# Attention over 257 keys: the last key's product as one full-width matmul, and the output projection issued one row later

## The chip, the cores and the metric

One NeuronCore of a Trainium2 chip runs the whole program. The metric is the device time of one execution in microseconds (us); less is better. The table below gives three such times. The trace comes from one more execution, taken by the hardware profiler.

## The reference, cut to what matters

```python
x = x + xattn(layernorm(x), ctx, ctx, Wq, bq, Wk, bk, Wv, bv, Wo, bo)   # x (64, 32, 128), ctx (64, 257, 128)
x = x + recurrent_cell(layernorm(x), ...)                               # 32 steps, state 4 x 32 x 32 for each batch
x = x + expert_mlp(layernorm(x), ...)                                   # 8 experts, one for each token
...
q, k, v = proj(query), proj(key), proj(value)           # 16 heads of 8
attn = softmax(q @ k.T / sqrt(8))                       # 32 queries by 257 keys
out = (attn @ v) @ Wo.T + bo
```

Everything is float32. The change lies in the first line, the cross attention of 64 batches. 257 keys are two chunks of 128 and one key more.

## The kernel before

Each engine has its own program, and semaphores tie them together. The attention is a software pipeline over 64 batches; one turn of it is called a row here (`row(b, pos, i)` on each engine). `per_group` writes rows 0 to 3 and 60 to 63 out and puts rows 4 to 59 into a hardware loop of 14 turns with four rows each, so `pos % 4` tells the place in a group of four batches.

A row of TensorE (PE) holds, in this order: `scores` of batch b+2 (L359: four matmuls with 32 partitions each, one for each group of four heads), `V` of batch b+2 (L346 twice and L348), `transposes` of the probabilities of batch b (L370, eight of 128x128), `av` of batch b-1, and `K` of batch b+4 (L330). In `av` the stationary operand of L386 is a 128x32 piece of `Vsb`, the output goes to 32 partitions of `bank[3]`; four head groups by two key chunks make eight such matmuls. The 257th key has a product of its own: GpSimd (POOL) forms `pv` = last row of V times the last key's probability (L766, `last_key`), and L389 adds it to `bank[3]` by a matmul of each head group's 128x32 piece of `pv` with the identity.

```python
for g in range(NG):
    last = mm(heads(g), pv[:, pos % 2, g, :], C("ident"), start=False, stop=True)
last.then_inc(av_mm, 1)
```

After each four batches, VectorE (DVE) takes the heads' own blocks out of `bank[3]` (`own_heads`, L920, in the row with `pos % 4 == 1`), POOL sums them in two additions (`sum_heads`, L773 and L775, in the same row, after `normalise` and `last_key`) into `osum`, PE multiplies by Wo (`out_projection`, L334) into the last quarter of `bank[2]`, and DVE adds the result to x (`add_attention`, L927), which raises `x1_ok`. PE reaches L334 inside `V` of the row with `pos % 4 == 2`, after V's wait for `k_sb` (ScalarE's copy of K out of `bank[2]`, L601) and a wait for `osum_ok`. What stands behind it on PE is the rest of that row.

`bank[2]` is shared: K's 257 columns, V's 384 columns and the projection's last 128 follow each other in it. `K` of the projection's row therefore waits for `x1_ok`. Other links that the change touches or that could come up behind it: `scores` waits for `ex_ok` (ScalarE's exponentials, L608, of the batch before), `last_key` waits for `av_mm` (two batches back, since `pv` has two buffers), `transposes` wait for `pn_ok` (POOL's `normalise`, L757).

After the attention come a layer norm, the features of the recurrent cell, 32 steps of it (DVE L1052, L1069, L1078, L1059; PE L452 and L466), and the routed expert layer.

Of the kernel before, what the change touches and what calls it, by code (L numbers as in the profile page):

```python
# [25 lines left out]
NG = H // HG  # L26
# [30 lines left out]
def build(nc, xT, ctxT, cst_d, w1_d, w2_d, out_d, sorted_d):  # L57
# [5 lines left out]
    with ExitStack() as ctx:  # L63
        def sb(name, shape, dtype=fp32):
            return ctx.enter_context(nc.sbuf_tensor(name, shape, dtype))

        def sem(name):
            return ctx.enter_context(nc.semaphore(name))

        bank = [ctx.enter_context(nc.psum_tensor(f"bank{i}", [128, 512], fp32)) for i in range(4)]  # L70
# [9 lines left out]
        def C(name):  # L80
            return cst[:, COL[name][0]:COL[name][1]]
# [11 lines left out]
        pv = sb("pv", [128, 2, NG, HG * DH])  # L93
# [89 lines left out]
        pt_even, pt_odd, av_mm, rinv_ok, pn_ok, pv_ok, own_ok, ohalf_ok, osum_ok, mask_ok = (  # L183
            sem(n) for n in ("pt_even", "pt_odd", "av_mm", "rinv_ok", "pn_ok", "pv_ok", "own_ok", "ohalf_ok", "osum_ok", "mask_ok"))
# [41 lines left out]
        def cols(c, w=CH):  # L226
            return slice(c * w, (c + 1) * w)
# [49 lines left out]
        def _(pe):  # L277
            mm, tr = nc.tensor.matmul, nc.tensor.transpose
# [43 lines left out]
            def K(b, pos, fours):  # L322
                pe.wait_ge(ctx_in[pos % 4], 16 * fours)
                if pos >= 1:
                    pe.wait_ge(v_sb, b if pos <= 2 else b - 1)
                if pos == 3:
                    pe.wait_ge(k_sb, b)
                if pos >= 8 and pos % 4 == 2:
                    pe.wait_ge(x1_ok, fours - 2)
                mm(bank[2][:, 0:S_CTX], C("wk"), ctxr[:, pos % 4, 0:S_CTX], start=True, stop=True).then_inc(k_mm, 1)  # L330

            def out_projection(n):
                pe.wait_ge(osum_ok, n)
                mm(bank[2][:, 3 * D:4 * D], C("wo"), osum[:, :, :].rearrange("p r q -> p (r q)"),  # L334
                   start=True, stop=True).then_inc(wo_mm, 1)

            def V(b, pos, fours_done):
                if pos >= NB - 2:
                    pe.wait_ge(k_sb, NB)
                    pe.wait_ge(v_sb, b)  # L340
                else:
                    pe.wait_ge(k_sb, b + 1 if pos <= 1 else b + 2)
                if fours_done is not None:
                    out_projection(fours_done)
                for c in range(NFULL):
                    mm(bank[2][:, c * D:(c + 1) * D], ctxr[:, pos % 4, c * KCH:(c + 1) * KCH], C("wv"),  # L346
                       start=True, stop=True)
                mm(bank[2][:, NFULL * D:(NFULL + 1) * D], ctxr[:, pos % 4, LAST:S_CTX].to_broadcast([128, KCH]), C("wv"),  # L348
                   start=True, stop=True).then_inc(v_mm, 1)

            def scores(b, pos):
                pe.wait_ge(k_sb, b + 1)
                pe.wait_ge(qbd_ok, b + 1)
                if pos >= 1:
                    pe.wait_ge(ex_ok, 2 * b)
                for half in range(2):
                    for g in (2 * half, 2 * half + 1):
                        r = slice(32 * g, 32 * g + 32)
                        last = mm(bank[4 + g][:, 0:S_CTX], qbd[r, pos % 2, :, :], Ksb[r, pos % 2, :], start=True, stop=True)  # L359
                    last.then_inc(sc_mm, 1)  # L360

            def transposes(b, pos, half):
                if half == 0:
                    pe.wait_ge(pn_ok, b + 1)
                if pos >= 1:
                    pe.wait_ge(pt_odd if half else pt_even, b)
                for g in range(2):
                    for c in range(NFULL):
                        k = g * NFULL + c
                        last = tr(bank[half][:, k * 128:(k + 1) * 128],  # L370
                                  P[:, pos % 4, 2 * half + g, c * KCH:(c + 1) * KCH], C("ident"))
                last.then_inc(pt_mm, 1)

            def av(b, pos, i):
                if pos >= 4 and pos % 4 == 0:
                    pe.wait_ge(own_ok, i)
                pe.wait_ge(pt_even, b + 1)
                pe.wait_ge(pt_odd, b + 1)
                pe.wait_ge(pv_ok, b + 1)

                def heads(g):
                    return bank[3][32 * g:32 * g + 32, pos % 4 * 128:pos % 4 * 128 + 128]

                for c in range(NFULL):
                    for g in range(NG):
                        mm(heads(g), Vsb[:, pos % 4, c, 32 * g:32 * g + 32], PT[:, pos % 2, g // 2, g % 2, c, :],  # L386
                           start=(c == 0), stop=False)
                for g in range(NG):
                    last = mm(heads(g), pv[:, pos % 2, g, :], C("ident"), start=False, stop=True)  # L389
                last.then_inc(av_mm, 1)  # L390

            def row(b, pos, i):
                if pos < NB - 2:
                    scores(b + 2, pos + 2)
                    if pos == 6:
                        pe.wait_ge(rest_in, 16)
                    V(b + 2, pos + 2, i if pos % 4 == 2 and pos > 2 else None)
                elif pos % 4 == 2:
                    pe.wait_ge(v_sb, NB)
                    out_projection(i)  # L400
                for half in range(2):
                    transposes(b, pos, half)
                if pos >= 1:
                    av(b - 1, pos - 1, i)
                if pos < NB - 4:
                    K(b + 4, pos + 4, i + 2)
# [114 lines left out]
            for c in range(NC):  # L521
                if c >= 2:
                    pe.wait_ge(tx_sb, c - 1)
                for k in range(4):
                    last = tr(bank[2 + c % 2][:, k * D:(k + 1) * D], xn[:, cols(4 * c + k, D)], C("ident"))
# [6 lines left out]
            for c in range(NC):  # L532
                if c >= 2:
                    pe.wait_ge(tx_sb, NC + c - 1)
                for k in range(4):
                    last = tr(bank[6 + c % 2][:, k * D:(k + 1) * D], x[:, cols(4 * c + k, D)], C("ident"))
# [326 lines left out]
        def _(dve):  # L863
# [31 lines left out]
            def maxes(b, pos, half):  # L895
                dve.wait_ge(sc_mm, 2 * b + half + 1)
                v.tensor_reduce(nmx[:, pos % 2, 2 * half:2 * half + 2], pair[half][:, :, 0:S_CTX], AX.X, ALU.max,  # L897
                                negate=True).then_inc(mx_ok, 1)

            def v_out(b, pos):  # L900
                dve.wait_ge(v_mm, b + 1)
                v.tensor_copy(Vsb[:, pos % 4, :, :].rearrange("k c d -> k (c d)"),  # L902
                              bank[2][:, 0:(NFULL + 1) * D]).then_inc(v_sb, 1)
# [5 lines left out]
            def inverse_sums(b, pos):  # L909
                dve.wait_ge(ex_ok, 2 * b + 2)  # L910
                if pos >= 2:
                    dve.wait_ge(pn_ok, b - 1)
                v.reciprocal(rinv[:, pos % 2, :], rsum[:, pos % 2, :]).then_inc(rinv_ok, 1)  # L913
# [3 lines left out]
            def own_heads(b, n):  # L917

                dve.wait_ge(av_mm, b + 1)
                v.scalar_tensor_tensor(avm[:, :].rearrange("p (r x) -> p r x", r=4),  # L920
                                       bank[3][:, :].rearrange("p (r x) -> p r x", r=4), C("bv"),
                                       hmask.rearrange("p h q -> p (h q)").unsqueeze(1).to_broadcast([D, 4, HG * T]),
                                       ALU.add, ALU.mult).then_inc(own_ok, 1)

            def add_attention(b, n):
                dve.wait_ge(wo_mm, n)
                v.scalar_tensor_tensor(x_tb[:, bass.ds(b - 3, 4), :], bank[2][:, 3 * D:4 * D].rearrange("p (r q) -> p r q", r=4),  # L927
                                       C("bo"), x_tb[:, bass.ds(b - 3, 4), :], ALU.add, ALU.add).then_inc(x1_ok, 1)

            def row(b, pos, i):  # L930
                if pos < NB - 1:
                    inverse_sums(b + 1, pos + 1)
                if pos % 4 == 1 and pos > 1:
                    own_heads(b - 2, i)
                if pos < NB - 2:
                    maxes(b + 2, pos + 2, 0)
                    maxes(b + 2, pos + 2, 1)
                    v_out(b + 2, pos + 2)
                if pos == 6:
                    dve.wait_ge(rest_in, 16)  # L940
                if pos % 4 == 2 and pos > 2:
                    add_attention(b - 3, i)
                pt_out(b, pos)

            dve.wait_ge(mask_ok, 1)
# [381 lines left out]
```

## Time and profile before

| | |
|---|---|
| three timed runs | 799.29, 800.26, 804.2 us; median 800.26 |
| the profiled execution's own time | 799.57 us |
| its span in the trace | 797.5 us |
| PE busy in the span | 651.3 us (82%) |
| DVE, POOL, ScalarE (ACT) busy | 603.9, 517.3, 411.6 us |
| attention loop | from about 45 to 279 us |

The span runs from the first to the last instruction that the trace holds; the profiled execution took 2.1 us more than its span. Each float32 matmul or weight load appears as two records. PE stands for matmuls, PEld for weight loads; the end of a matmul record is modelled, its start is not. "idle before <-releaser" is the time the engine stood still ahead of an instruction, and what ended it.

### The profile page before, as it was taken

How to read it: one execution, taken by the hardware profiler on the slowest of the kernel's cores; microseconds unless marked ns; L12 is line 12 of the kernel's file. 1: busy time of each engine (PE TensorE's matmuls, PEld its weight loads, DVE VectorE, ACT ScalarE, POOL GpSimd, SP SyncE). 2: the span in 40 equal slices, each digit the busy share in tenths (PEclk: the TensorE clock that was granted, in tenths of full speed). 3: DMA queues.
4: the chain of work that ended last, by engine and by line, in shares of the span. 5: the costliest groups of instructions: out<-in, count | busy, mean ns of one | idle time of the engine just before them, and what ended most of it. 6: DMA issues, size and time to landing. Idle time of an engine off the chain costs nothing.

```text
span 797.5 us, 18008 instructions
## 1 busy us (share of the span) xinstructions
PE 651.3 (82%) x6171; PEld 544.9 (68%) x6171; DVE 603.9 (76%) x1002; ACT 411.6 (52%) x1038; POOL 517.3 (65%) x417
## 2 busy tenths in 40 slices
PE   7799999999999979458777787777888777970796
PEld 5477677666667657358777777777777777770796
DVE  3476667666766655989999999999999999640574
ACT  2476777767776734324444444444444444420554
POOL 1367777777777741647788888888888886007244
PEclk9899999999999999778999999999999999965899
DMA  4011111111111590000000000000000000222331
GB/s 165 21 36 34 33 33 33 27 33 33 33 33 33 108 141 2 0 0 1 1 1 0 0 0 0 0 0 0 0 0 0 0 0 0 106 106 99 96 91 49
DMA packets 27045, 26.90 MB, mean 34 GB/s; under 512 B 5152, under 2 KB 25120, under 8 KB 26640
## 3 DMA queue, kind: packets, MB, share of 16 engines
q1 hardware_dynamic: 25520, 22.99, 11.8%
q0 software_dynamic: 1504, 3.62, 1.3%
q8 instruction: 13, 0.21, 0.1%
q14 instruction: 8, 0.07, 0.0%
HBM read 18.44 MB, written 8.17 MB: 33 GB/s over the span
## 4 chain that ended last, share of the span: by engine, by line
PE 42%; DVE 35%; issue 13%; POOL 5%; DVEq 2%; DMA 1%; ACT 1%; POOLq 0%; SPq 0%; ACTq 0%
DVE P L1052 9%; DVE pair L1069 8%; DVE pair L1078 7%; PE bank L370 7%; PE bank L346 5%; PE bank L386 5%; PE pair L359 4%; PE bank L330 4%; PE bank L452 3%; DVE S L1059 2%; POOL sorted_dram L853 2%; PE bank L389 2%; PE bank L348 2%; DVE dlt L1064 2%; POOL A L773 1%
## 5 line engine op out<-in xcount | busy, mean ns | idle before, releaser
L452 PE MATMUL bank<-P,cst 128*128 128x128 f32 x1024 | 153.6, 298 | 82.7 <-DVE P L1052 82.7
L452 PEld LDWEIGHTS bank<-P,cst 128*128 128x128 f32 x1024 | 132.5, 202 | 94.4 <-DVE P L1052 94.4
L820 POOL TENSOR_TENSOR A<-S,now 128x1024 f32<-128x1024 f32 x64 | 122.3, 1912 | 72.4 <-DVE S L1059 47.9
L829 POOL TENSOR_TENSOR QP<-S,now 128x1024 f32<-128x1024 f32 x64 | 150.4, 2370 | 1.3 <-PE bank L466 0.8
L608 ACT ACTIVATE rowf<-pair,nmx 128x257 f32<-128x257 f32 x256 | 118.0, 474 | 24.7 <-DVE nmx L897 24.7
L897 DVE TENSOR_REDUCE nmx<-pair 128x2 f32<-128x514 f32 x128 | 82.7, 687 | 62.3 <-PE pair L359 62.2
L757 POOL TENSOR_TENSOR rowf<-rowf,rinv 128x1028 f32<-128x1028 f32 x64 | 121.6, 1900 | 6.3 <-DVE rinv L913 6.3
L466 PE MATMUL bank<-QP,cst 128*128 128x128 f32 x1024 | 120.2, 273 | 2.0 <-POOL QP L829 1.4
L661 ACT ACTIVATE pair<-pair 128x1024 f32<-128x1024 f32 x64 | 64.6, 1009 | 106.0 <-DVE pair L1078 103.0
L466 PEld LDWEIGHTS bank<-QP,cst 128*128 128x128 f32 x1024 | 117.3, 188 | 2.3 <-POOL QP L829 1.6
L1059 DVE SCALAR_TENSOR_TENSOR S<-pair,wown,SP 128x1024 f32<-128x1024 f32 x64 | 82.0, 1281 | 2.9 <-ACT pair L661 1.1
L666 ACT ACTIVATE SP<-S,omw 128x1024 f32<-128x1024 f32 x64 | 73.1, 1144 | 15.0 <-DVE S L1059 15.0
L1069 DVE TENSOR_TENSOR pair<-dlt,bank 128x1024 f32<-128x1024 f32 x64 | 78.7, 1229 | 2.2
L1078 DVE TENSOR_TENSOR pair<-pair,A 128x1024 f32<-128x1024 f32 x64 | 78.5, 1227 | 1.1
L1052 DVE TENSOR_TENSOR P<-S,bank 128x1024 f32<-128x1024 f32 x64 | 77.6, 1213 | 0.1
L766 POOL TENSOR_TENSOR pv<-Vsb,rowf 128x128 f32<-128x128 f32 x64 | 25.9, 405 | 67.3 <-PE bank L389 67.1
L370 PE MATMUL bank<-cst,rowf 128*128 128x128 f32 x512 | 67.2, 275 | 0.0
L601 ACT ACTIVATE Ksb<-bank,cst 128x257 f32<-128x257 f32 x64 | 30.5, 476 | 59.6 <-PE bank L330 59.6
L370 PEld LDWEIGHTS bank<-cst,rowf 128*128 128x128 f32 x512 | 58.9, 143 | 0.2 <-issue 0.2
L608 ACT ACTIVATION_READ_ACCUMULATOR rowf<-pair,nmx 128x1 f32 x256 | 52.0, 203 | 0.0
L330 PE MATMUL bank<-ctxr,cst 128*128 128x257 f32 x128 | 45.6, 438 | 3.7 <-DVE Vsb L902 2.2
L346 PEld LDWEIGHTS bank<-cst,ctxr 128*128 128x128 f32 x256 | 33.8, 192 | 20.3 <-ACT Ksb L601 19.3
(170 smaller groups left out, 1078.6 us busy)
## 6 DMA issues: line engine op xcount, KB each, us to landing
ctxr<-in_ctxT_dram SPq DMA_DIRECT2D x64, 129.0 KB, 2.1
sorted_in<-sorted_dram SPq DMA_DIRECT2D x23, 129.0 KB, 2.0
sorted_dram<-cst SPq DMA_DIRECT2D x2, 1472.0 KB, 16.0
S<-in_w_dram SPq DMA_DIRECT2D x1, 2048.0 KB, 8.1
xcn<-in_w_dram SPq DMA_DIRECT2D x1, 2048.0 KB, 7.9
out_dram<-cst SPq DMA_DIRECT2D x1, 1472.0 KB, 15.7
cst<-in_cst_dram SPq DMA_DIRECT2D x1, 1343.0 KB, 8.2
x<-in_xT_dram SPq DMA_DIRECT2D x4, 256.0 KB, 4.9
```

Source lines behind the costliest of these rows:

```text
L370: last = tr(bank[half][:, k * 128:(k + 1) * 128], P[:, pos % 4, 2 * half + g, c * KCH:(c + 1) * KCH], C("ident"))
L452: last = mm(part, C("minus"), P1[:, g, :, m:m + 4], start=(m == 0), stop=(m == N_ST - 4))
L466: last = mm(bank[3][:, 0:4 * N_ST], C("ident"), QP[:, pos % 2, :, :, m:m + 2].rearrange("p g i j -> p (g i) j"), start=(m == 0), stop=(m = ...
L608: last = af(P[:, pos % 4, g, :], bank[4 + g][:, 0:S_CTX], ACT.Exp, bias=nmx[:, pos % 2, g:g + 1], accum_out=rsum[:, pos % 2, g:g + 1])
L757: pool.tensor_tensor(P[:, pos % 4, :, :], P[:, pos % 4, :, :], rinv[:, pos % 2, :].unsqueeze(2).to_broadcast([128, NG, S_CTX]), ALU.mult). ...
L820: pool.tensor_tensor(A[:, g, :, :], S[:, pos % 2, g, :, :], now[:, pos % 2, g, :].unsqueeze(2).to_broadcast([128, N_ST, N_ST]), ALU.mult). ...
L829: pool.tensor_tensor(QP[:, pos % 2, g, :, :], S[:, (pos + 1) % 2, g, :, :], now[:, pos % 2, 2:3, :].to_broadcast([128, N_ST, N_ST]), ALU.m ...
L897: v.tensor_reduce(nmx[:, pos % 2, 2 * half:2 * half + 2], pair[half][:, :, 0:S_CTX], AX.X, ALU.max, negate=True).then_inc(mx_ok, 1)
L1052: v.tensor_tensor(P1[:, g, :, :], S[:, pos % 2, g, :, :], key_rows(pos, g), ALU.mult).then_inc(p1_ok, 1)
L1059: v.scalar_tensor_tensor(flat(S[:, (pos + 1) % 2, g, :, :]), pair[g][:, :, :].rearrange("p a f -> p (a f)"), wown[:, bass.ds(t, 1), g], fl ...
L1069: v.tensor_tensor(pair[g][:, :, :].rearrange("p a (i j) -> p (a i) j", j=N_ST), dlt[:, g, :].unsqueeze(2).to_broadcast([128, N_ST, N_ST]), ...
L1078: v.tensor_tensor(psg, psg, A[:, g, :, :], ALU.add).then_inc(arg_ok, 1)
```

## The change

The last key's product becomes one matmul whose stationary operand is all 128 columns of `pv`, written over all 128 partitions of the same columns of `bank[3]`. The output projection moves from the row with `pos % 4 == 2` to the one with `pos % 4 == 3`, on PE and on DVE; the wait for `x1_ok` ahead of K and the one for `rest_in` move with it. POOL's and ACT's programs stay as they are.

```diff
@@ K
-                if pos >= 8 and pos % 4 == 2:
+                if pos >= 8 and pos % 4 == 3:
                     pe.wait_ge(x1_ok, fours - 2)
@@ av
-                for g in range(NG):
-                    last = mm(heads(g), pv[:, pos % 2, g, :], C("ident"), start=False, stop=True)
-                last.then_inc(av_mm, 1)
+                mm(bank[3][:, pos % 4 * 128:pos % 4 * 128 + 128], pv[:, pos % 2, :, :].rearrange("p g d -> p (g d)"), C("ident"),
+                   start=False, stop=True).then_inc(av_mm, 1)
@@ row of PE
-                    if pos == 6:
+                    if pos == 7:
                         pe.wait_ge(rest_in, 16)
-                    V(b + 2, pos + 2, i if pos % 4 == 2 and pos > 2 else None)
-                elif pos % 4 == 2:
+                    V(b + 2, pos + 2, i if pos % 4 == 3 and pos > 3 else None)
+                elif pos % 4 == 3:
                     pe.wait_ge(v_sb, NB)
                     out_projection(i)
@@ row of DVE
-                if pos == 6:
+                if pos == 7:
                     dve.wait_ge(rest_in, 16)
-                if pos % 4 == 2 and pos > 2:
-                    add_attention(b - 3, i)
+                if pos % 4 == 3 and pos > 3:
+                    add_attention(b - 4, i)
```

The last row of the loop (`pos % 4 == 3`) on PE, before; `osum` is the summed heads, `ctxr` the context, `pv` the last key's share:

```order
L359 MATMUL pair<-Ksb,qbd 128x257 [waits ex_ok]
L359 MATMUL pair<-Ksb,qbd 128x257 x3
L342 REGISTER_ALU
L346 MATMUL bank<-cst,ctxr 128x128 [waits k_sb]
L346 MATMUL bank<-cst,ctxr 128x128
L348 MATMUL bank<-cst,ctxr 128x128
L370 MATMUL bank<-cst,rowf 128x128 [waits pt_even,pn_ok]
...
L386 MATMUL bank<-rowf,Vsb 32x128 x7
L389 MATMUL bank<-cst,pv 32x128 x4
L330 MATMUL bank<-ctxr,cst 128x257 [waits v_sb,ctx_in3]
```

The same row on PE, now:

```order
L359 MATMUL pair<-Ksb,qbd 128x257 [waits ex_ok]
L359 MATMUL pair<-Ksb,qbd 128x257 x3
L342 REGISTER_ALU [waits rest_in]
L334 MATMUL bank<-osum,cst 128x128 [waits osum_ok,k_sb]
L346 MATMUL bank<-cst,ctxr 128x128 x2
L348 MATMUL bank<-cst,ctxr 128x128
L370 MATMUL bank<-cst,rowf 128x128 [waits pt_even,pn_ok]
...
L386 MATMUL bank<-rowf,Vsb 32x128 x7
L388 MATMUL bank<-cst,pv 128x128
L330 MATMUL bank<-ctxr,cst 128x257 [waits x1_ok,v_sb,ctx_in3]
```

The projection with its wait for `osum_ok` now stands here, K has the wait for `x1_ok`, and one matmul of 128 columns stands where four of 32 stood (in every row).

The last two rows of the loop on DVE, before; the addition to x is L927:

```order
L897 TENSOR_REDUCE nmx<-pair 128x2 [waits sc_mm]
L901 REGISTER_ALU
L902 COPY Vsb<-bank 128x384 [waits v_mm]
L927 ISA [waits wo_mm,rest_in]
L927 SCALAR_TENSOR_TENSOR x<-bank,cst,x 128x4x32
L907 COPY rowf<-bank 128x512 [waits pt_mm]
L913 RECIPROCAL rinv<-rsum 128x4 [waits pn_ok,ex_ok]
```

The last row of the loop on DVE, now (its lines have moved up by one, so the addition is L926):

```order
L896 TENSOR_REDUCE nmx<-pair 128x2 [waits sc_mm]
L900 REGISTER_ALU
L901 COPY Vsb<-bank 128x384 [waits v_mm]
L926 ISA [waits wo_mm,rest_in]
L926 SCALAR_TENSOR_TENSOR x<-bank,cst,x 128x4x32
L906 COPY rowf<-bank 128x512 [waits pt_mm]
L210 REGISTER_ALU
L210 COMPARE_AND_BRANCH
```

The addition keeps its place between the copy of V and the copy of the transposes, one row later.

## Rows read from the trace of the kernel before

**Rows 1.** Windows view, the attention loop: busy us of each engine, clock, DMA

```profile
57.00:300.00 243.00, 229.19 (x2844) 164.98 (x2844) 162.02 (x318) 165.44 (x569) 171.65 (x202) 1.00 0.24 48
```

**Rows 2.** Timeline of PE, two rows: start us, us, instruction, [idle before]

```profile
152.45 0.72 PE L359 MATMUL pair<-Ksb,qbd 32*128 32x257 f32 x8
153.17 0.71 PE L346 MATMUL bank<-cst,ctxr 128*128 128x128 f32 x4
153.72 0.39 PE L348 MATMUL bank<-cst,ctxr 128*128 128x128 f32 x2
153.94 1.04 PE L370 MATMUL bank<-cst,rowf 128*128 128x128 f32 x8
154.91 0.64 PE L386 MATMUL bank<-rowf,Vsb 128*32 128x128 f32 x16
155.37 0.40 PE L389 MATMUL bank<-cst,pv 128*32 128x128 f32 x8
155.70 0.70 PE L330 MATMUL bank<-ctxr,cst 128*128 128x257 f32 x2
156.33 0.72 PE L359 MATMUL pair<-Ksb,qbd 32*128 32x257 f32 x8
157.65 0.46 PE L334 MATMUL bank<-osum,cst 128*128 128x128 f32 x2 [0.60 <-POOL osum L775]
157.95 0.61 PE L346 MATMUL bank<-cst,ctxr 128*128 128x128 f32 x4
```

**Rows 3.** Waits view, 60 to 270 us: us in total, times, longest

```profile
PE bank L334 <- POOL osum L775: 7.2, 12, 0.6
```

**Rows 4.** Timeline, first and last projection of the loop

```profile
59.65 0.46 PE L334 MATMUL bank<-osum,cst 128*128 128x128 f32 x2 [0.60 <-POOL osum L775]
...
271.99 0.46 PE L334 MATMUL bank<-osum,cst 128*128 128x128 f32 x2 [0.60 <-POOL osum L775]
```

**Rows 5.** Timeline of the weight loads (PEld) of the same two rows

```profile
153.17 0.52 PEld L346 LDWEIGHTS bank<-cst,ctxr 128*128 128x128 f32 x4 [0.41 <-ACT Ksb L601]
...
154.91 0.38 PEld L386 LDWEIGHTS bank<-rowf,Vsb 128*32 128x32 f32 x16 [0.17 <-issue]
...
155.70 0.30 PEld L330 LDWEIGHTS bank<-ctxr,cst 128*128 128x128 f32 x2 [0.20 <-issue]
...
157.62 0.30 PEld L334 LDWEIGHTS bank<-osum,cst 128*128 128x128 f32 x2 [0.98 <-ACT Ksb L601]
```

**Rows 6.** Timeline of the other engines in these rows

```profile
154.41 0.55 DVE L902 COPY Vsb<-bank 128x384 f32<-128x384 f32 x1
...
155.65 0.21 ACT L608 ACTIVATION_READ_ACCUMULATOR rowf<-pair,nmx 128x1 f32 x1
...
155.88 0.41 POOL L766 TENSOR_TENSOR pv<-Vsb,rowf 128x128 f32<-128x128 f32 x1 [1.10 <-PE bank L389]
...
157.05 0.45 POOL L775 TENSOR_TENSOR osum<-A 128x128 f32<-128x128 f32 x1
...
159.29 0.48 DVE L927 SCALAR_TENSOR_TENSOR x<-bank,cst,x 128x128 f32 x1
```

**Rows 7.** Groups of instructions, 60 to 270 us: xcount | busy us, mean ns

```profile
L386 PE MATMUL bank<-rowf,Vsb 128*32 128x128 f32 x832 | 33.5, 279 | 0.0
...
L389 PE MATMUL bank<-cst,pv 128*32 128x128 f32 x416 | 20.9, 273 | 0.0
```

**Rows 8.** Timeline, rows 61 and 62, the end of the attention

```profile
287.80 1.90 POOL L757 TENSOR_TENSOR rowf<-rowf,rinv 128x1028 f32<-128x1028 f32 x1
...
287.99 0.46 PE L334 MATMUL bank<-osum,cst 128*128 128x128 f32 x2 [1.96 <-POOL osum L775]
```

**Rows 9.** Timeline of DVE, first products of three steps of the recurrent cell

```profile
359.08 1.21 DVE L1052 TENSOR_TENSOR P<-S,bank 128x1024 f32<-128x1024 f32 x1
...
371.23 1.21 DVE L1052 TENSOR_TENSOR P<-S,bank 128x1024 f32<-128x1024 f32 x1
...
381.49 1.21 DVE L1052 TENSOR_TENSOR P<-S,bank 128x1024 f32<-128x1024 f32 x1
```

## The prediction

> **What bounds the kernel now.** I read the busy times by stage first. In the attention PE is busy for 229 of 243 us, every other engine for 162 to 172, at the full clock of 2.4 GHz [rows 1]. So a row there should last as long as PE's work in it, unless a wait stands in PE's way. The timeline of PE bears this out: a plain row, from scores to scores, takes 156.33 - 152.45 = 3.88 us, and its instructions follow each other without idle time [rows 2]. The one wait in it is PE's own for `osum`: 0.60 us, in one row of four [rows 2, 3]. It stands unchanged at the loop's first and last projection; these lie 212.34 us apart, 13 groups of 16.33 us [rows 4]. A group is three plain rows (11.64) and one of 4.69 us, 0.81 longer. So I look for two things only: what PE streams or drains differently in each of the 64 rows, and what becomes of the 0.81 in 14 groups of the loop. Other engines matter where one of them would come up late behind a PE that is earlier.
>
> **Part one: the projection one row later.** In its old row, V's first load could start 0.84 us after the row's start, as in the plain row (153.17 - 152.45 = 0.72, plus 0.11 for an exposed load, worked out below). `osum` is finished only at 157.05 + 0.45 = 157.50 [rows 6], 1.17 us into the row, and the projection's load starts at 157.62 [rows 5]. From its wait the row then pays twice: the wait, and the projection's own stream. The stream is two records at the spacing of full-width records, and L348's two records take 153.94 - 153.72 = 0.22 us [rows 2]. So of the 0.81 us, 0.22 or 0.23 stays and moves along, and 0.58 goes. With V's start put side by side: now 157.95, without a wait 157.05 (load) + 0.11 + 0.22 = 157.38, which gives 0.57. I take 0.57.
>
> Does the wait go? One row later `osum` is over 3 us old. What is late next? (a) K waits for `x1_ok` in the same row. DVE's copy of V starts 1.96 us into a plain row [rows 2, 6]; the addition follows after about 0.47 and lasts 0.48 [rows 6], so it is over at 2.9 us. K's load starts 155.70 - 152.45 = 3.25 us in [rows 5], 3.47 with the projection ahead: 0.5 us of cover. (b) Behind the addition on DVE stand the copy of the transposes, over 2 us before its use, and the next row's reciprocal, whose input is ready 3.41 us in [rows 6]; POOL needs that after it has formed `pv`, 0.8 us later. (c) The scores wait for the exponentials, ready at 155.86 [rows 6] for scores at 156.33: 0.47 us of cover, the shortest. The old projection row had more of it, and the new one has 0.22 more. None of the three is used up. No DMA's issue moves but the loads of the context, which come earlier with the rows that free their buffers.
>
> 14 groups x 0.57 = 8.0 us off. A fifteenth projection stands in row 62, with 1.96 us of wait. That wait hides another: POOL's `normalise` for the last batch ends at 289.70 [rows 8], and the last transposes need it, so this one gives nothing.
>
> **Part two: one matmul for four.** It removes 8 narrow records from each of 64 rows and adds 2 full ones. Narrow: L386 and L389 together start 24 records from 154.91; the last starts at 155.37 + 0.40 - 0.273 = 155.50 [rows 2, 7]. K's load starts 0.20 us after that, with idle time that no instruction explains ("issue") [rows 5]. The other way round, from full to narrow, it is the same: the last transpose starts at 153.94 + 1.04 - 0.273 = 154.71 (taking the same length), the narrow load at 154.91, 0.20 later [rows 2, 5]. Behind such a switch the first load is exposed: V's four records and its load take 153.72 - 153.17 = 0.55, which is 0.44 of stream and 0.11 of load [rows 2].
>
> Now the sum for K's first column. Before: load at 155.70, plus 0.11, is 155.81. After: the last record of L386 starts at 154.91 + 0.64 - 0.273 = 155.28; the switch puts the load of `pv` at 155.48; 0.11 for it, 0.22 for the two records; K's load lies beside them. K starts at 155.81. The difference is 0.00 us a row, because the four narrow matmuls ran side by side and the switch only changes its place from behind `pv` to ahead of it. The counted times are rounded to 0.01, and three of them enter: 0.03 a row, 2 us in all, is what this sum can miss by arithmetic alone.
>
> The row shows 0.17 to 0.20 us of unexplained idle time ahead of each load of another width [rows 5]. The Trainium skill, TensorEngine Tiling (Array Packing), Key Properties, says that a change of the tiling mode, not of the tile alone, drains TensorE. By that rule the number of drains in a row stays what it was and the sum is 0; without it, with the idle time ahead of K put down to K alone, the merged product would save it, 64 x 0.20 = 12.8 us. The trace agrees with the rule at two kinds of switch.
>
> Bounds for this part: below, the drain disappears, -0.20 a row (-12.8 us). Above, the full matmul has to wait for the narrow results in the same bank (modelled end 155.55 in place of 155.48, +0.07), and K's load is not hidden but waits the same 0.20 behind the last full record: K then starts at 155.55 + 0.11 + 0.11 + 0.20 + 0.11 = 156.08, +0.27 a row (+17 us). I take 0, to which both neighbouring switches point.
>
> A side effect: `av_mm` comes later, since the last record of `pv` now starts at 155.70 and not at 155.50. POOL's L766 waits for it (1.10 us) [rows 6]. In the loop L766 ends at 156.29; even with 1.2 us for the sum of the heads, one small product and `normalise` (1.90 us, [rows 8]) behind it, POOL is done by about 160, and the transposes that need it stand in the row after, past 161. At the end it doesn't: POOL sets the pace of rows 62 and 63, and the last `own_heads` waits for it. I count +0.2 us once.
>
> **Sum.** -8.0 + 0 + 0.2 = -7.8 us. The profiled execution took 799.57 us, so 791.8. The median of the timed runs is 0.7 above the profiled one.
>
> **Rivals.** (1) Merging is cheaper than I say. The 24 narrow records start every 0.59 / 23 = 0.026 us; if that pace is one of issue, six records fewer save 0.154 us a row, 64 x 0.154 = 9.9 us, and the time is 781.9. For it: the even pace. Against it: four narrow records at this pace take 0.10, just the 0.11 of a full one, so they cost what the array needs. The Trainium skill, TensorE: Matmul & The Clock Gate, Part 1, has starts never closer than about 25 ns however small the matmul; the trace's 0.026 lies on that floor, which is why this rival has a chance. (2) Another wait takes the place of that for `osum`: K for `x1_ok`, or the scores for the exponentials, by 0.2 to 0.57 us in each group. Time: up to 799.8. Against it: 0.47 us of cover in each. (3) Merging costs about half of its upper bound, +0.1 a row: 798.2. (4) Slower than before: the full matmul between narrow ones and K costs its upper bound, a drain on both sides: +17 - 7.8 = 808.8. It decides from 7.8 / 64 = 0.12 us a row. Against it: V, L348 and the transposes, all of full width, follow each other with loads hidden [rows 2]. (5) The clock after the attention: steps of the cell take 12.15 us where PE starts cold and 10.26 warm [rows 9]. If all that follows shifts by 8 us, one such step more or fewer may fall out: 1.9 us either way, around each of the cases.
>
> **How the numbers follow.** Forecast 0.70, rival 1 0.12, rival 2 0.06, rival 3 0.08, rival 4 0.04; rival 5 widens them all. A change by 1% (8.0 us) is about what a measurement of this kernel can tell from none. My forecast of -7.8 lies right on that border, so half of its 0.70 goes to faster and half to same; rival 1 is faster, 2 and 3 are same, 4 is slower. That makes 0.47, 0.49 and 0.04. The range: 2 us of arithmetic and 1.9 of clock around 791.8 give 788 to 796; 786 takes in part of rival 1, 798 part of rivals 2 and 3.
>
> **What would show it.** In the changed trace: L334 without idle time ahead of it and in a row of about 4.10 us, the other rows 3.88, a group of 15.76 for 16.33; the load of `pv` about 0.20 behind the last narrow record and K's without "issue" ahead of it. I am wrong in part two if plain rows differ from 3.88 by more than 0.03, in part one if PE waits at K's L330 or at L359 in the row with the projection.

## The result, and the profile after

22 runs of the changed kernel beside 22 of the kernel before gave medians of 795.17 us (792.09 to 797.81) and 800.39 us (794.12 to 804.26). The ratio is 0.9939, 95% interval 0.992 to 0.9958: 4.9 us less, within 3.4 to 6.4 us. The profiled execution took 797.15 us by its own time, with a span of 795.1 us.

The timeline of PE in the changed kernel, a plain row, the next plain row, and the row with the projection (columns as in [rows 2], which these answer):

```profile
150.88 0.71 PE L359 MATMUL pair<-Ksb,qbd 32*128 32x257 f32 x8
...
153.35 0.64 PE L386 MATMUL bank<-rowf,Vsb 128*32 128x128 f32 x16
...
153.92 0.49 PE L388 MATMUL bank<-cst,pv 128*128 128x128 f32 x2
...
154.77 0.72 PE L359 MATMUL pair<-Ksb,qbd 32*128 32x257 f32 x8
...
158.66 0.72 PE L359 MATMUL pair<-Ksb,qbd 32*128 32x257 f32 x8
...
159.38 0.49 PE L334 MATMUL bank<-osum,cst 128*128 128x128 f32 x2
...
162.77 0.72 PE L359 MATMUL pair<-Ksb,qbd 32*128 32x257 f32 x8
```

Both plain rows take 3.89 us, the projection's row 4.11 where its like took 4.69. L334 has no idle time ahead of it any more; its weight load begins as soon as ScalarE's copy of K has left the bank, as V's load does in a plain row:

```profile
159.38 0.30 PEld L334 LDWEIGHTS bank<-osum,cst 128*128 128x128 f32 x2 [0.41 <-ACT Ksb L600]
```

The weight loads of the row that begins at 150.88, same timeline (answers to [rows 5]):

```profile
153.34 0.38 PEld L386 LDWEIGHTS bank<-rowf,Vsb 128*32 128x32 f32 x16 [0.17 <-issue]
...
153.92 0.30 PEld L388 LDWEIGHTS bank<-cst,pv 128*128 128x128 f32 x2 [0.20 <-issue]
...
154.14 0.30 PEld L330 LDWEIGHTS bank<-ctxr,cst 128*128 128x128 f32 x2
```

The unexplained 0.20 us that stood ahead of K's load now stands ahead of that of `pv`, and K's load lies beside the merged product. The last narrow record starts at 153.35 + 0.64 - 0.27 = 153.72, the wide load 0.20 later.

First and last projection of the loop (answers to [rows 4]):

```profile
64.67 0.49 PE L334 MATMUL bank<-osum,cst 128*128 128x128 f32 x2
...
269.87 0.49 PE L334 MATMUL bank<-osum,cst 128*128 128x128 f32 x2
```

They lie 205.20 us apart: 13 groups of 15.785 us, for 16.334 before. That is 0.549 us a group and 7.7 us in the 14 groups of the loop. The two spans differ by only 2.4 us. Nearly all of the rest went where the change has no instruction. Two rows of each kernel's timeline show one such place, the layer norm that follows the attention; first before:

```profile
294.91 0.49 PE L334 MATMUL bank<-osum,cst 128*128 128x128 f32 x2 [2.19 <-POOL osum L775]
295.97 1.98 PE L285 MATMUL bank<-x,cst 128*128 128x512 f32 x4 [0.57 <-DVE x L927]
```

then after, with the row for the last transposes:

```profile
283.97 1.09 PE L370 MATMUL bank<-cst,rowf 128*128 128x128 f32 x8 [1.30 <-POOL rowf L756]
...
289.22 0.49 PE L334 MATMUL bank<-osum,cst 128*128 128x128 f32 x2 [2.17 <-POOL osum L774]
290.27 3.59 PE L285 MATMUL bank<-x,cst 128*128 128x512 f32 x4 [0.56 <-DVE x L926]
```

The same four records take 3.59 us in place of 1.98. The windows view of the changed kernel has, behind PE's busy time and the number of its instructions, the granted clock as a share of 2.4 GHz, then the DMA share and GB/s:

```profile
287.00:290.00 3.00, 0.53 (x3) 1.00 0.99 280
290.00:293.00 3.00, 2.73 (x4) 0.52 0.13 38
293.00:296.00 3.00, 3.00 (x12) 0.91 0.00 0
```

0.50 is 1.2 GHz. PE was idle for most of 287 to 290, and the clock that was 2.4 GHz until then is 1.2 GHz for most of the three microseconds after. Before, the clock stayed at 2.4 GHz in this place. A stretch at 2.4 GHz is called warm below, one at 1.2 GHz cold.

This table adds up both profiles by stretch; each boundary is the start of the row named. "Again" is a second profile of each kernel, taken with the experiments below.

| stretch, us | before | before again | after | after again |
|---|---|---|---|---|
| start to the seventh row's scores (L359) | 58.34 | 59.12 | 60.07 | 59.16 |
| to the layer norm (first L285) | 237.63 | 237.63 | 230.20 | 230.36 |
| to the cell's first product (DVE `P<-S`) | 38.68 | 38.68 | 40.29 | 41.54 |
| its first five steps | 58.45 | 58.44 | 56.88 | 56.38 |
| to the last layer norm (L285) | 294.47 | 294.48 | 294.54 | 294.47 |
| last layer norm to the count of experts (`eeq`) | 21.90 | 21.89 | 23.88 | 22.21 |
| to the first expert tile | 32.06 | 31.80 | 32.19 | 32.37 |
| expert layer to the end of the span | 55.97 | 55.96 | 57.05 | 57.01 |

The second line is the change: 237.63 - 230.20 = 7.43 us, and 7.27 in the second pair. It begins with these rows, before and after:

```profile
58.34 0.72 PE L359 MATMUL pair<-Ksb,qbd 32*128 32x257 f32 x8
```

```profile
60.07 0.72 PE L359 MATMUL pair<-Ksb,qbd 32*128 32x257 f32 x8
```

The lines behind it have the same instructions in both kernels. The first line also holds a few rows with the merged product and the arrival of the inputs, and the line to the first expert tile is mostly a wait for a DMA. Where a stretch got longer, its granted clock is lower. The start, the last layer norm and the expert layer in the windows view, before:

```profile
0.00:58.34 58.34, 48.15 (x381) 0.94 0.24 76
687.57:709.47 21.90, 21.90 (x122) 0.72 0.00 1
741.53:797.50 55.97, 48.99 (x391) 0.96 0.27 77
```

and after:

```profile
0.00:60.07 60.07, 50.07 (x350) 0.89 0.23 73
681.98:705.86 23.88, 23.88 (x122) 0.66 0.00 1
738.05:795.10 57.05, 50.07 (x391) 0.92 0.27 76
```

The layer norm's stretch costs 1.6 and 2.9 us more after, but the first steps of the cell give 1.6 and 2.1 back, so the two together cost 0.04 and 0.8 us. The rest is 1.7 and 0.0 us in the start, 2.0 and 0.3 in the last layer norm, and 1.1 in both pairs in the expert layer. In all, the spans lack 5.0 us of the 7.43 in the first pair and 2.8 of the 7.27 in the second.

### The profile page after: what moved, and what is told of

Read it like the earlier page. It is cut to its first block, busy times and chain, and to the rows that moved or that the text cites. A ratio compares the mean times of both kernels' runs of the same rounds, so it can differ in the third digit from the quotient of the medians.

```text
span 795.1 us, 17240 instructions
## 1 busy us (share of the span) xinstructions
PE 657.6 (83%) x5787; PEld 548.2 (69%) x5787; DVE 604.3 (76%) x1002; ACT 412.1 (52%) x1038; POOL 517.4 (65%) x417
## 3 DMA queue, kind: packets, MB, share of 16 engines
q1 hardware_dynamic: 25520, 22.99, 11.7%
## 4 chain that ended last, share of the span: by engine, by line
PE 45%; DVE 36%; issue 13%; POOL 3%; DVEq 2%; DMA 1%; ACT 0%; POOLq 0%; SPq 0%; ACTq 0%
DVE P L1051 9%; DVE pair L1068 8%; DVE pair L1077 7%; PE bank L370 7%; PE pair L359 5%; PE bank L346 5%; PE bank L386 5%; PE bank L330 4%; PE bank L388 3%; DVE S L1058 2%; POOL sorted_dram L852 2%; PE bank L451 2%; PE bank L348 2%; DVE dlt L1063 2%; PE pair L290 1%
## 5 line engine op out<-in xcount | busy, mean ns | idle before, releaser
L451 PE MATMUL bank<-P,cst 128*128 128x128 f32 x1024 | 151.9, 295 | 83.0 <-DVE P L1051 83.0
L451 PEld LDWEIGHTS bank<-P,cst 128*128 128x128 f32 x1024 | 130.7, 200 | 94.8 <-DVE P L1051 94.8
L359 PE MATMUL pair<-Ksb,qbd 32*128 32x257 f32 x512 | 46.9, 436 | 1.3 <-ACT Ksb L600 1.2
```

The lines of the kernel that those rows point to most:

```text
L451: last = mm(part, C("minus"), P1[:, g, :, m:m + 4], start=(m == 0), stop=(m == N_ST - 4))
```

## The experiments

### The move alone

The last key's product stays four narrow matmuls, the rest is the changed kernel.

```diff
-                mm(bank[3][:, pos % 4 * 128:pos % 4 * 128 + 128], pv[:, pos % 2, :, :].rearrange("p g d -> p (g d)"), C("ident"),
-                   start=False, stop=True).then_inc(av_mm, 1)
+                for g in range(NG):
+                    last = mm(heads(g), pv[:, pos % 2, g, :], C("ident"), start=False, stop=True)
+                last.then_inc(av_mm, 1)
```

> The projection moved as in the change, the last key's product left as four narrow matmuls. Theory A (the move gives all, the merged product costs nothing in a row): plain rows 3.88 to 3.89 us, the projection's row 4.10 to 4.11, a group of 15.77 to 15.79 us as in the changed kernel, 0.55 below before; POOL's product of the last key starts 0.2 us earlier after its wait than with the merged product, and the attention's tail (last loop projection to last projection) is 0.2 to 0.3 us shorter than in the changed kernel. Time 7.7 us below before where the clock falls alike. Rival (the merged product costs in each row): groups shorter than 15.74 us here.

792.45 us median (788.03 to 795.22, 12 runs), ratio to before 0.9893 (0.9854 to 0.9931). The first and the last projection of its loop:

```profile
63.51 0.49 PE L334 MATMUL bank<-osum,cst 128*128 128x128 f32 x2
...
268.41 0.49 PE L334 MATMUL bank<-osum,cst 128*128 128x128 f32 x2
```

13 groups of 15.762 us: 0.572 below before, which is the whole gain of the loop, and 0.023 below the changed kernel. The merged product therefore costs 0.006 us a row, 0.3 us in the loop. From the last loop projection to the last of all the changed kernel needs 19.35 us and this one 18.80, 0.55 less, for 0.2 to 0.3 expected. The rival, that merging costs 0.01 us or more in each row, is out. By the ratio the whole is 8.6 us below before (5.5 to 11.7), where 7.7 was expected; the runs of this kernel span 7 us, so this alone doesn't tell it from the 4.9 us of the changed kernel.

### The merged product alone

The kernel before with the one wide matmul; the projection stays in its old row.

```diff
-                for g in range(NG):
-                    last = mm(heads(g), pv[:, pos % 2, g, :], C("ident"), start=False, stop=True)
-                last.then_inc(av_mm, 1)
+                mm(bank[3][:, pos % 4 * 128:pos % 4 * 128 + 128], pv[:, pos % 2, :, :].rearrange("p g d -> p (g d)"), C("ident"),
+                   start=False, stop=True).then_inc(av_mm, 1)
```

> The merged product alone, the projection left in its old row. Theory A: plain rows 3.88 to 3.89 us; the wait for osum grows from 0.60 to about 0.80 us since av_mm comes 0.2 us later and POOL's sum stands behind it, so a group is 16.53 us for 16.33, and the time 2.8 us (14 x 0.2) above before. Rival (merging itself saves or costs): plain rows off 3.88 by more than 0.03 us, and the time by 64 times that.

802.93 us (799.44 to 807.43, 12 runs), ratio 1.0052 (1.0014 to 1.009): slower, by 4.2 us. Its timeline at the projection:

```profile
57.43 0.49 PE L388 MATMUL bank<-cst,pv 128*128 128x128 f32 x2
...
58.01 0.40 POOL L765 TENSOR_TENSOR pv<-Vsb,rowf 128x128 f32<-128x128 f32 x1 [1.11 <-PE bank L388]
58.37 0.72 POOL L772 TENSOR_TENSOR A<-avm 128x256 f32<-128x256 f32 x1
59.17 0.45 POOL L774 TENSOR_TENSOR osum<-A 128x128 f32<-128x128 f32 x1
...
59.77 0.46 PE L334 MATMUL bank<-osum,cst 128*128 128x128 f32 x2 [0.76 <-POOL osum L774]
```

The reader sees the whole chain here. `av_mm` comes with the last record of the wide matmul, POOL's product of the last key waits for it, the sums of the heads stand behind that on POOL, and PE waits 0.76 us in place of 0.60. The loop's projections run from 59.77 to 274.43, 13 groups of 16.512 us, 0.178 more than before, or 2.5 us in 14. In the expectation it was 0.20 and 2.8. The other 1.7 us of the 4.2 are within the interval; in this profile the clock also fell in row 62, behind PE's wait of 1.93 us there, and the stretch from the seventh row to the layer norm took 242.30 us, 4.7 more than before. So merging is a loss by itself, and costs little only because the move takes the longer wait away.

### The clock held in part, in both kernels

Extra matmuls whose results nobody reads, where PE is idle: while the attention's pipeline fills, ahead of the last projection, ahead of the cell's first step, and in its first two steps.

```diff
+            def filler(b, n):
+                for _ in range(n):
+                    mm(bank[b][:, 0:128], C("wq"), C("wk"), start=True, stop=True)
...
                 K(b, b, 1)
+                filler(0, 2)
                 scores(b, b)
                 V(b, b, None)
+                filler(0, 4)
             K(2, 2, 1)
+            filler(0, 2)
...
             av(NB - 1, NB - 1, 0)
+            filler(0, 8)
             out_projection(NB // 4)
...
                 rows(c)
+            filler(3, 40)
...
                         readout(t - 2, pos - 2, half)
+                else:
+                    filler(3, 16)
```

> The kernel before with extra matmuls of constants, whose results nobody reads, in five stretches where PE stands still: while the pipeline of the attention fills, ahead of the last projection, ahead of the cell's first step, and in its first two steps in place of the readouts. Theory C (the clock's fall after such stretches costs several us, and by a different amount from run to run): the granted clock stays at 2.4 GHz there, the cell's first steps take 10.2 to 10.3 us in place of up to 12.1, the time is 5 to 9 us below before, and the runs lie closer together than the 10 us that 22 runs of before span. Rival (the clock costs little): time within 2 us of before.

> The changed kernel with the same extra matmuls. Theory C (of the loop's 7.7 us about 2.5 were lost to a clock that fell earlier or longer in the changed kernel's runs): with the clock held in both, this kernel is 7 to 8 us below the filled kernel before. Rival D (the change costs 2 to 3 us elsewhere, outside the loop, whatever the clock): the two filled kernels stay 4.5 to 5.5 us apart.

The kernel before came to 793.89 us (789.73 to 794.49, 12 runs), the changed one to 782.91 (781.54 to 784.13, 6 runs). The first expectation held for the time: 7.8 us by the medians, and 5 us of spread for 10. The second did not: the two are 11 us apart, more than either theory allowed. The profiles say why. From the seventh row to the layer norm they take 239.07 and 230.14 us, 8.9 apart, since in the first the clock fell in row 62 (the sixteen records of L386 took 1.08 us for 0.65, the last transposes 1.97 for 1.09). The last layer norm has no filler, and takes 24.21 us in the one profile and 17.96 in the other:

```profile
679.66 1.98 PE L285 MATMUL bank<-x,cst 128*128 128x512 f32 x4
...
703.87 0.39 PE L541 MATMUL pair<-eeq,cst 128*128 128x128 f32 x2
```

in the filled kernel before, and in the filled changed kernel

```profile
673.53 1.98 PE L285 MATMUL bank<-x,cst 128*128 128x512 f32 x4
...
691.49 0.64 PE L540 MATMUL pair<-eeq,cst 128*128 128x128 f32 x2
```

The same instructions, 6.25 us apart. On the way from the layer norm through the first steps of the cell it is the other way round: the changed kernel takes 40.34 and 52.45 us there, the kernel before 38.69 and 50.95. This pair tells nothing on the change yet; it tells where the largest piece of the scatter lies.

### The clock held in the last layer norm too

As above, with 22 for 16 in the cell's first steps, eight matmuls of 512 columns in the last layer norm and 30 of them in the idle time ahead of the expert layer.

```diff
-                    filler(3, 16)
+                    filler(3, 22)
...
+                def wide_filler():
+                    if s == 2:
+                        mm(bank[1][:, :], C("wq"), cst[:, 0:512], start=True, stop=True)
...
                     last.then_inc(ln_var, 1)
+                    wide_filler()
...
                         use(c - 1)
+                        wide_filler()
...
             pe.wait_ge(slot_ok, 1)
+            for _ in range(30):
+                mm(bank[1][:, :], C("wq"), cst[:, 0:512], start=True, stop=True)
```

> The filled kernel before, with more extra matmuls whose results nobody reads: 22 for 16 in each of the cell's first two steps, eight of 512 columns in the last layer norm, 30 of 512 columns in PE's 28 us of idle time ahead of the expert layer. Theory C': the times of one kernel scatter over 5 to 10 us because the clock falls, or not, in the pipeline's fill, at the attention's end, in the cell's first steps and above all in the last layer norm and behind it (18 us warm against 22 to 24 us in the profiles so far). With all five held at 2.4 GHz, runs of this kernel span less than 2 us. The eight matmuls in the last layer norm cost up to 7 us themselves.

> The changed kernel with the same. Theory C' (the change saves 7.4 us wherever the clock is the same; the 4.9 us measured are that saving less a clock that falls at other places): 7.2 to 7.7 us below e5_before_held, spread under 2 us. Rival D (the change itself loses 2.5 us outside the loop): 4.5 to 5.5 us below. Rival E (11 us, as the two kernels filled before stood apart, is the true saving): 10 to 12 us.

794.39 us (792.33 to 796.54, 7 runs) and 787.11 us (785.36 to 788.01, 6 runs): 7.3 us apart. The attention from the seventh row, the kernel before first:

```profile
56.67 0.72 PE L365 MATMUL pair<-Ksb,qbd 32*128 32x257 f32 x8
...
294.35 1.98 PE L285 MATMUL bank<-x,cst 128*128 128x512 f32 x4 [0.57 <-DVE x L946]
```

and the changed one:

```profile
55.44 0.72 PE L365 MATMUL pair<-Ksb,qbd 32*128 32x257 f32 x8
...
285.66 1.98 PE L285 MATMUL bank<-x,cst 128*128 128x512 f32 x4 [0.56 <-DVE x L945]
```

That is 237.68 and 230.22 us, and every stretch behind it is the same within 0.02: 40.35 and 40.34, 52.55 and 52.56, 294.41 and 294.42, 23.03 twice, 34.21 twice, 55.10 and 55.08. So where the clock is alike, the change is worth 7.46 us and costs nothing behind the attention; rival D (2.5 us lost by the change itself outside the loop) and rival E (11 us) are out. The starts differ by another 1.23 us (56.67 and 55.44), ahead of the stretch that the change shortens: the first matmul waited for x until 5.55 us in the one and 4.90 in the other, and the first products, cold in both, took 0.6 us longer. The spreads of 4.2 and 2.65 us are more than the 2 us expected: the stretch from the layer norm to the cell takes 40.35 and 40.34 us in these profiles, where 38.68 is possible, so the clock isn't held there.

> The moved projection without the merged product, with the same. By the loop (15.76 against 15.785 us a group, 14 groups) and the attention's tail (18.80 against 19.35 us), 0.8 to 0.9 us below e6_after_held. Rival (merging is worth having): at or above e6_after_held.

783.87 us (783.24 to 786.55, 6 runs), ratio to before 0.9789 (0.9754 to 0.9825), the lowest ratio of all; the lowest median is that of the filled changed kernel, 782.91 us, with a ratio of 0.9803 (0.9753 to 0.9853) to the runs of before beside it. It is 3.2 us below the changed kernel with the same extra matmuls, for 0.8 to 0.9 expected. The profiles give 229.43 us against 230.22 for the attention, which is the 0.8; the other part is clock, 38.68 against 40.34 us up to the cell and 50.93 against 52.56 in its first steps.

> As e7_move_held, without the eight matmuls in the last layer norm. If those cost more than the clock's fall there does on average (0 to 6 us), this one is 1 to 7 us faster than e7_move_held, with a spread of 4 us or more again; it should be the fastest of all so far, 780 to 785 us. Rival (the clock in the layer norm matters more than their cost): slower than e7_move_held.

785.88 us (783.1 to 786.57, 6 runs). Not faster than the one above, where 1 to 7 us faster was expected, and its last layer norm takes 24.22 us against 23.03 with eight more matmuls in it: in this pair of profiles the clock was worth 1.2 us more than the matmuls that hold it. The 2 us between the medians are within their ranges, so I rest nothing else on them. The pair shows one thing more. Up to the last layer norm the two kernels have the same instructions, and yet the stretch from the first layer norm to the cell took 38.68 us in the one profile and 40.33 in the other.

### Only the fall at the attention's end

```diff
             av(NB - 1, NB - 1, 0)
+            for _ in range(8):
+                mm(bank[0][:, 0:128], C("wq"), C("wk"), start=True, stop=True)
             out_projection(NB // 4)
```

> The changed kernel with eight extra matmuls ahead of the last projection, where PE stands still for 2.2 us. In its profile the clock fell there and the first four products of the layer norm took 3.4 us in place of 1.8. Theory F (this fall belongs to the changed kernel, whose PE is idle for 1.3 and 2.2 us in its last rows, and makes up most of the 2.4 us that are missing): this kernel is 1.5 to 2.4 us below the changed kernel run beside it, and its mean granted clock higher by 0.003 or more. Rival G (the missing time is spread over the later stretches, and their clock falls at other moments because all of them start earlier): within 1 us of the changed kernel.

> The kernel before with the same eight matmuls in the same place. Theory F: no change within 1 us, since the clock stayed up there in its profile. Rival G: the same, or up to 2 us either way where the runs fall into other groups; then the place alone doesn't decide.

> The changed kernel once more, for a second profile and twelve or so runs beside e9_after_tail. Theory F: its layer norm starts cold again (L285's first four products 3.4 us). Rival G: the cold stretches lie elsewhere in this profile. Either way the loop's group is 15.785 us and the stretch from the seventh row's scores to the layer norm 230.2 us plus what the clock takes.

> The kernel before once more, for a second profile: groups of 16.33 us, the stretch from the seventh row's scores to the layer norm 237.6 us where the clock stays up. A time in the group near 804 us (clock 0.943) would show in its profile which stretches fell that were warm at 799.6.

The changed kernel with the eight matmuls came to 785.19 us (783.44 to 794.37, 6 runs), beside 795.37 (793.56 to 795.57, 7 runs) without them. The kernel before with them: 801.28 (798.66 to 803.97, 12 runs), beside 800.04 (795.33 to 803.36, 18 runs) without, ratio 1.0023 (1.0004 to 1.0042). In the changed kernel with them, the timeline at the attention's end reads

```profile
286.10 0.49 PE L334 MATMUL bank<-osum,cst 128*128 128x128 f32 x2 [0.39 <-POOL osum L776]
287.16 1.98 PE L285 MATMUL bank<-x,cst 128*128 128x512 f32 x4 [0.57 <-DVE x L928]
```

and in the second profile of the changed kernel without them

```profile
288.31 0.64 PE L334 MATMUL bank<-osum,cst 128*128 128x128 f32 x2 [2.17 <-POOL osum L774]
289.52 3.78 PE L285 MATMUL bank<-x,cst 128*128 128x512 f32 x4 [0.57 <-DVE x L926]
293.09 3.00 PE L285 MATMUL pair<-x,cst 128*128 128x512 f32 x4
```

Idle time ahead of the last projection was 0.39 us for 2.17, L285 ran at full speed, and the stretch from the layer norm to the cell took 38.68 us, as in all three profiles of the kernel before without other extra matmuls (the third, with the eight: 38.66). All three profiles without extra matmuls in which the projection is moved (the changed kernel twice, the move alone) have the cold start: 40.29, 41.54 and 41.45 us. That much of theory F is shown: the fall is there in the changed kernel and costs 1.6 to 2.9 us in this stretch. That it makes up most of what is missing is not: the first steps of the cell give 1.6 to 2.1 us of it back.

Nor is it shown that the eight matmuls take the fall away. L285 took 1.98 us in all eight profiles that have them. But in the filled changed kernel the clock fell about 7 us behind the start of L285, in the same stretch, which took 40.34 us:

```profile
293.29 1.80 PE L297 MATMUL bank<-cst,rstd 128*128 128x128 f32 x8
```

where the changed kernel with the eight alone took 1.14 us for such records. The same later fall is in four of the eight. That the move alone brings the fall is not shown either: the merged product alone and the filled kernel before had one a row earlier, in row 62, where the three profiles of before named above had none.

The changed kernel with the eight matmuls was expected to give 1.5 to 2.4 us, and gave 10. In its profile the last layer norm takes 17.95 us in place of 22.21 to 23.88, and the start is 2 to 3 us shorter, though the start ends more than 220 us ahead of the eight matmuls. Two of its six runs, at 791.44 and 794.37 us with mean granted clocks of 0.948 and 0.944, lie apart from the other four at 783.44 to 786.07 with 0.962, a clock that none of the changed kernel's 29 runs reached (0.948 at most). So more differs than the stretch that the eight matmuls stand in, and how much of the 10 us is theirs isn't shown; what decides the clock in the last layer norm stays open. The second profile of before (800.06 us) fell in the same group as the first, and told nothing of the group near 804.

## Why the prediction was right or wrong

**The time.** 791.8 was forecast, 795.2 measured, inside the range of 786 to 798. The forecast saving of 7.8 us is the saving of the stretch that the change touches, measured as 7.43, 7.27 and 7.46 us; the kernel as a whole got 4.9. So the sum was near for the stretch, and the time lies inside the range because the range reaches about 6 us to either side, not because the clock was foreseen. The chances named faster by over 1% and same almost alike; it was the latter, by more than the hair's breadth that I saw.

**Part one, the move.** Forecast 0.57 a group, a group of 15.76 us, a row of 4.10. The move alone gives 0.572, 15.762 and 4.10. The three candidates for the next wait (K for `x1_ok`, DVE's copy and reciprocal, the scores for the exponentials) show no idle time on PE at L330 and L359, so their cover of about 0.5 us was enough, and rival 2 is out. With the merged product the group gains 0.549, so the term of 8.0 us for 14 groups measured 7.7.

**Part two, the merged product.** Forecast 0.00 a row; measured 0.006. The switch behind the last narrow record is 0.20 us as forecast, and it moved as forecast. The reading that each load of another width has 0.17 to 0.20 us of idle time ahead of it was too wide, as the same row of the kernel before has a third kind of switch, from K to the scores on 32 partitions:

```profile
156.33 0.31 PEld L359 LDWEIGHTS pair<-Ksb,qbd 32*128 32x128 f32 x8 [0.33 <-issue]
```

The changed kernel has the same 0.33 us there, so it doesn't enter the sum. Rivals 1, 3 and 4, at -0.154, +0.1 and +0.27 a row, are all far from this. The step that was mis-sized is the side effect of the later `av_mm`: the sum has 0.2 us once for the end of the attention. The held kernels with and without the merged product differ by 0.8 us from the seventh row to the layer norm, 0.3 in the loop and 0.5 in the last rows, where POOL sets the pace and waits for that semaphore in turn.

**The clock.** This step failed. Rival 5 had the clock as one more or one less cold step of the cell, 1.9 us either way, and around zero. Such a step did fall out, the fifth one; its end before, and its start and end after, are these rows:

```profile
393.10 1.21 DVE L1052 TENSOR_TENSOR P<-S,bank 128x1024 f32<-128x1024 f32 x1
```

```profile
377.19 1.21 DVE L1051 TENSOR_TENSOR P<-S,bank 128x1024 f32<-128x1024 f32 x1
...
387.44 1.21 DVE L1051 TENSOR_TENSOR P<-S,bank 128x1024 f32<-128x1024 f32 x1
```

Before, it began at 381.49 [rows 9]. So it took 11.61 us before and 10.25 after, and 11.60 and 10.26 in the second pair: 1.4 us gained. But the runs showed more cold time at other places, which the prediction put at nothing: the last layer norm, the expert layer, in one pair the start, and the layer norm behind the attention, where the clock fell in both profiles of the changed kernel and in neither of before. PE was idle for 1.30 and for 2.17 us in the changed kernel's last rows ahead of it, and for 1.96 and 2.19 us in those of before, without a fall. I had written that the fifteenth projection's wait "gives nothing" and stopped there. It gave nothing in time, but idle time of PE moved, and the clock behind it was not the same. That the one made the other is not shown: why the 2.17 us were followed by a fall and the 2.19 were not stays open.

How much the clock explains can be estimated from the runs, each of which has its mean granted clock. The changed kernel's first 22 runs lie between 0.940 and 0.948, with a mean of 0.9435 and 795.15 us. The 41 runs of before beside the first two rounds of experiments lie between 0.941 and 0.958, with a mean of 0.9476 and 800.67 us. The times are 5.5 us apart. By a straight line through the runs, 0.001 of clock goes with 0.53 us within the changed kernel and with 0.64 within the kernel before, so the 0.0041 between the means is 2.2 or 2.6 us. The sum, about 7.7 or 8.1, is near the 7.4 of the stretch.

## What to carry to other kernels

Where a matmul of full width replaces several narrow ones that run side by side, count the changes of width and the time of the last narrow start, not the instructions: here four became one for 0.006 us a row, and the later semaphore cost more, 0.18 us a group beside the old wait and 0.5 us at the end. The move without the merged product takes 0.8 us less from the seventh row to the layer norm. A wait that a profile shows with its full length in each turn (0.60 us in 14 groups) comes back almost in full (0.57) when its consumer moves to where the value is ready, if the next waits have cover. And when a stretch of 7 us vanishes, look at where the engine's idle times lie afterwards: with a spread of 10 us between runs of one kernel, only stretches compared one by one, or kernels in which the clock was the same, told what the change is worth.

## What the runs showed of the hardware that was not expected

The same instructions of the last layer norm took 17.95 to 17.96, 21.85 to 22.21, or 23.88 to 24.22 us in eleven profiles without extra matmuls in it, in three groups. The mean granted clock over it was 0.95 in one of the first group (the changed kernel with eight matmuls ahead of the last projection), 0.71 in the second profile of the changed kernel, and 0.65 in the filled kernel before, with PE busy all through in the latter two. The merged product alone, without any extra matmul, was in the first group too, with 17.96 us. Which group a run falls in moves its time by up to 6 us, and no run here shows what decides it. The steady steps of the cell up to the last layer norm, at 2.4 GHz all through, are the same in every profile, 294.41 to 294.54 us. Of the cell's first steps, the first two, with no readout beside them, took about 12.0 us or a little more cold and 10.1 to 10.2 when the extra matmuls held the clock.
